# Expert blocks of 128 rows in place of 256 in a routed expert layer

### What does this kernel compute?

```python
def _expert(x, Wg, Wu, Wd):              # Wg, Wu: 256 x 128, Wd: 128 x 256
    return jax.nn.silu(x @ Wg.T) * (x @ Wu.T) @ Wd.T
shared = _expert(x, Wg_s, Wu_s, Wd_s)
logits = jnp.einsum('bsh,eh->bse', x, Wr) + rb
probs = jax.nn.sigmoid(logits)
scores, idx = jax.lax.top_k(probs, TOP_K)            # TOP_K = 2, E_ROUTED = 8
cw = (jax.nn.one_hot(idx, E_ROUTED) * scores[..., None]).sum(-2)
out = shared
for e in range(E_ROUTED):
    out = out + cw[..., e:e + 1] * _expert(x, Wg[e], Wu[e], Wd[e])
```

### Which lines change?

A block has 128 rows in place of 256, and there are 71 in place of 39 (9088 rows in place of 9984). Each block has one turn, two down matmuls, one result copy and one scatter, where it had two turns, four matmuls, two copies and two scatters. The 12 gate and up matmuls of a block stay 12, over 128 columns in place of 256; silu and product go over 256 columns in place of 512. The buffers stay eight and four, each half as large. The writing of the blank rows goes from two DMAs for each region to one, over the same regions; the spare rows behind each region are half as many.

```diff
-BLK, NB = 256, 39
+BLK, NB = 128, 71
@@ sync, attention: blank rows
-                for half in range(2):
-                    sp.dma_start(net.rows[first:first + repeats * BLK].rearrange("(n s p) c -> s p n c", s=2, p=P)[half],
-                                 blank[:, e % 2, half].unsqueeze(1).to_broadcast([P, repeats, ROW])).then_inc(blanks[e % 2], 16)
+                sp.dma_start(net.rows[first:first + repeats * BLK].rearrange("(n p) c -> p n c", p=P),
+                             blank[:, e % 2].unsqueeze(1).to_broadcast([P, repeats, ROW])).then_inc(blanks[e % 2], 16)
@@ sync, experts
-                    sp.wait_ge(scattered[(b - XS) % YS], 32 * ((b - XS) // YS + 1))
+                    sp.wait_ge(scattered[(b - XS) % YS], 16 * ((b - XS) // YS + 1))
                     sp.wait_ge(row_turned, b - XS + 1)
                 row = sp.value_load(table[0:1, 1, b:b + 1], min_val=0, max_val=ROWS - BLK)
-                sp.dma_start(xs[:, b % XS], net.rows[bass.ds(row, BLK), :].rearrange("(s p) c -> p s c", p=P)).then_inc(row_in[b % XS], 16)
+                sp.dma_start(xs[:, b % XS], net.rows[bass.ds(row, BLK), :]).then_inc(row_in[b % XS], 16)
@@ tensor: turn
-                for s in range(2):
-                    ins = nc.tensor.transpose(ps[:, XT[b % 2], s * P:(s + 1) * P], xs[:, b % XS, s, 0:P], net.ident[:])
-                ins.then_inc(row_turned, 1)
+                nc.tensor.transpose(ps[:, XT[b % 2], 0:P], xs[:, b % XS, 0:P], net.ident[:]).then_inc(row_turned, 1)
@@ tensor: down product
-                for s in range(2):
-                    for half in range(2):
-                        ins = nc.tensor.matmul(ps[:, DOWN[v % 2], s * P:(s + 1) * P], hid[:, u % 4, half * BLK + s * P:half * BLK + (s + 1) * P],
+                for half in range(2):
+                    ins = nc.tensor.matmul(ps[:, DOWN[v % 2], 0:P], hid[:, u % 4, half * BLK:(half + 1) * BLK],
@@ scalar: silu and result copy
-                nc.scalar.activation(gate[:, u % 2, :], ps[:, GATE[u % 2], :], ACT.Silu, scale=1.0 / WSCALE).then_inc(silu_done, 1)
+                nc.scalar.activation(gate[:, u % 2, 0:cols], ps[:, GATE[u % 2], 0:cols], ACT.Silu, scale=1.0 / WSCALE).then_inc(silu_done, 1)
-                    act.wait_ge(scattered[b % YS], 32 * (b // YS))
-                for s in range(2):
-                    ins = nc.scalar.activation(ys[:, b % YS, s, :], ps[:, DOWN[v % 2], s * P:(s + 1) * P], ACT.Copy,
-                                               scale=xs[:, b % XS, s, P + 1:P + 2])
-                ins.then_inc(down_out, 1)
+                    act.wait_ge(scattered[b % YS], 16 * (b // YS))
+                nc.scalar.activation(ys[:, b % YS, :], ps[:, DOWN[v % 2], 0:P], ACT.Copy, scale=xs[:, b % XS, P + 1:P + 2]).then_inc(down_out, 1)
@@ vector: product
-                nc.vector.tensor_tensor(hid[:, u % 4, :], gate[:, u % 2, :], ps[:, UP[u % 2], :], ALU.mult).then_inc(hid_done, 1)
+                nc.vector.tensor_tensor(hid[:, u % 4, 0:cols], gate[:, u % 2, 0:cols], ps[:, UP[u % 2], 0:cols], ALU.mult).then_inc(hid_done, 1)
@@ gpsimd: scatter
-                for s in range(2):
-                    nc.gpsimd.indirect_dma_start(out=yd, out_offset=bass.IndirectOffsetOnAxis(ap=xs[:, b % XS, s, P:P + 1].bitcast(U32), axis=0),
-                                                 in_=ys[:, b % YS, s, :], in_offset=None).then_inc(scattered[b % YS], 16)
+                nc.gpsimd.indirect_dma_start(out=yd, out_offset=bass.IndirectOffsetOnAxis(ap=xs[:, b % XS, P:P + 1].bitcast(U32), axis=0),
+                                             in_=ys[:, b % YS, :], in_offset=None).then_inc(scattered[b % YS], 16)
```

More of the change, by code:

```diff
@@ L68, in attentions @@
         x_all, c_all = net.x_all, net.c_all
-        raw2, blank = sb("raw2", [P, 2, WCOLS]), sb("blank", [P, 2, 2, ROW])
+        raw2, blank = sb("raw2", [P, 2, WCOLS]), sb("blank", [P, 2, ROW])
         xc_hi, xc_lo = sb("xc_hi", [P, 2, 2, P], F16), sb("xc_lo", [P, 2, 2, P], F16)
@@ L145, in _ @@
             for n in range(2):
-                sp.wait_ge(blanks[n], 32 * EXP)
+                sp.wait_ge(blanks[n], 16 * EXP)
         @block.tensor
@@ L507, in blank_rows @@
                 if e > 1:
-                    pool.wait_ge(blanks[e % 2], 32 * (e // 2))
-                nc.gpsimd.iota(blank[:, e % 2, :, P].bitcast(U32), pattern=[[P, 2]], base=2 * TOK + e * BLK, channel_multiplier=1)\
+                    pool.wait_ge(blanks[e % 2], 16 * (e // 2))
+                nc.gpsimd.iota(blank[:, e % 2, P:P + 1].bitcast(U32), pattern=[[0, 1]], base=2 * TOK + e * BLK, channel_multiplier=1)\
                     .then_inc(blank_at, 1)
@@ L574, in feed_and_experts @@
         below, ones = sb("below", [P, P], BF16), sb("ones", [P, P], BF16)
-        steps_of, n_of = sb("steps_of", [1, 16]), sb("n_of", [1, EXP])
-        over, blocks_of = sb("over", [1, EXP, 16]), sb("blocks_of", [1, EXP])
+        steps_of, n_of = sb("steps_of", [1, CAP // BLK]), sb("n_of", [1, EXP])
+        over, blocks_of = sb("over", [1, EXP, CAP // BLK]), sb("blocks_of", [1, EXP])
         upto, part, end = sb("upto", [1, EXP, EXP]), sb("part", [1, EXP, EXP]), sb("end", [1, EXP])
@@ L579, in feed_and_experts @@
         e_of, first_of, row_of, table = sb("e_of", [1, NB]), sb("first_of", [1, NB]), sb("row_of", [1, NB]), sb("table", [1, 2, NB], I32)
-        xs, ys = sb("xs", [P, XS, 2, ROW]), sb("ys", [P, YS, 2, P])
+        xs, ys = sb("xs", [P, XS, ROW]), sb("ys", [P, YS, P])
         xsT_hi, xsT_lo = sb("xsT_hi", [P, 2, BLK], F16), sb("xsT_lo", [P, 2, BLK], F16)
@@ L620, in _ @@
                 if b >= XS:
-                    sp.wait_ge(scattered[(b - XS) % YS], 32 * ((b - XS) // YS + 1))
+                    sp.wait_ge(scattered[(b - XS) % YS], 16 * ((b - XS) // YS + 1))
                     sp.wait_ge(row_turned, b - XS + 1)
                 row = sp.value_load(table[0:1, 1, b:b + 1], min_val=0, max_val=ROWS - BLK)
-                sp.dma_start(xs[:, b % XS], net.rows[bass.ds(row, BLK), :].rearrange("(s p) c -> p s c", p=P)).then_inc(row_in[b % XS], 16)
+                sp.dma_start(xs[:, b % XS], net.rows[bass.ds(row, BLK), :]).then_inc(row_in[b % XS], 16)
             for n in range(YS):
-                sp.wait_ge(scattered[n], 32 * len(range(n, NB, YS)))
+                sp.wait_ge(scattered[n], 16 * len(range(n, NB, YS)))
             y_view = yd[0:2 * TOK].rearrange("(j n p) d -> j p n d", j=2, p=P)
@@ L745, in block_down_product @@
                 pe.wait_ge(hid_done, u + 1)
-                for s in range(2):
-                    for half in range(2):
-                        ins = nc.tensor.matmul(ps[:, DOWN[v % 2], s * P:(s + 1) * P], hid[:, u % 4, half * BLK + s * P:half * BLK + (s + 1) * P],
-                                               net.wd[:, bass.ds(e, 1), half, :].rearrange("p o n -> p (o n)"),
-                                               start=(s == 0 and half == 0), stop=(half == 1), skip_group_check=True)
+                for half in range(2):
+                    ins = nc.tensor.matmul(ps[:, DOWN[v % 2], 0:P], hid[:, u % 4, half * BLK:(half + 1) * BLK],
+                                           net.wd[:, bass.ds(e, 1), half, :].rearrange("p o n -> p (o n)"),
+                                           start=(half == 0), stop=(half == 1), skip_group_check=True)
                 ins.then_inc(down_full, 1)
@@ L815, in exponential, with silu @@
                 nc.scalar.activation(e_neg[:], logit[:], ACT.Exp, scale=-1.0).then_inc(e_done, 1)
-            def silu(u):
+            def silu(u, cols=GT):
                 act.wait_ge(unit_full, u + 1)
@@ L855, in _ @@
                     row_high(b + 1)
-                silu(block_unit(b))
+                silu(block_unit(b), 2 * BLK)
                 if b > 0:
@@ L960, in block_table @@
                                                     op1=ALU.add), 1)
-                then(nc.vector.tensor_tensor(over[:], n_of[:].unsqueeze(2).to_broadcast([1, EXP, 16]),
-                                             steps_of[:].unsqueeze(1).to_broadcast([1, EXP, 16]), ALU.is_gt), 2)
+                then(nc.vector.tensor_tensor(over[:], n_of[:].unsqueeze(2).to_broadcast([1, EXP, CAP // BLK]),
+                                             steps_of[:].unsqueeze(1).to_broadcast([1, EXP, CAP // BLK]), ALU.is_gt), 2)
                 then(nc.vector.tensor_reduce(blocks_of[:], over[:], AX.X, ALU.add), 3)
@@ L975, in block_table, with product @@
                 nc.vector.tensor_scalar(table[:, 1, :], row_of[:], float(BLK), None, ALU.mult).then_inc(table_done, 1)
-            def product(u):
+            def product(u, cols=GT):
                 dve.wait_ge(silu_done, u + 1)
@@ L1030, in _ @@
                     row_low(b + 1)
-                product(block_unit(b))
+                product(block_unit(b), 2 * BLK)
                 if b == 0:
@@ L1052, in _ @@
```

(2 more changed lines are left out.)

### Where does the old version spend its time?

One profiled execution on the slowest core, in us unless ns is written; L12 is line 12 of the kernel. 1 busy time (PEld: TensorE's weight loads), 2 busy tenths in 40 slices (PEclk: granted clock), 3 DMA queues, 4 the chain that ended last, 5 costly groups with the idle time before them and its releaser, 6 DMA issues. The chain is left out here.

```text
span 959.2 us, 36089 instructions
## 1 busy us (share of the span) xinstructions
PE 807.2 (84%) x15682; PEld 684.2 (71%) x15682; DVE 599.0 (62%) x1402; ACT 542.1 (57%) x794; POOL 503.6 (52%) x816
## 2 busy tenths in 40 slices
PE   0999989999999999999999998555555554999993
PEld 0788778888889888888888987343333332899972
DVE  3478777877777777777767776134444447444436
ACT  2577667776777777777777776222222222366640
POOL 6655546556655545655655555314444446377760
PEclk9999999999999999999999999576666676999997
DMA  9709981021000000000000000000000000233429
GB/s 250 231 4 235 246 228 42 14 78 34 3 14 25 14 15 25 14 4 3 4 3 3 4 3 3 1 1 23 24 23 24 23 23 31 74 108 105 110 65 257
DMA packets 76604, 57.39 MB, mean 60 GB/s; under 512 B 4784, under 2 KB 70064, under 8 KB 76320
## 3 DMA queue, kind: packets, MB, share of 16 engines
q1 hardware_dynamic: 71248, 44.51, 17.6%
q0 software_dynamic: 5200, 10.57, 3.5%
HBM read 25.14 MB, written 29.92 MB: 57 GB/s over the span
## 5 line engine op out<-in xcount | busy, mean ns | idle before, releaser
L501 POOL TENSOR_TENSOR a_prob<-a_prob,a_rtotal 128x512 f32<-128x512 f32 x128 | 134.3, 1071 | 142.6 <-DVE a_rtotal L403 142.5
L407 DVE TENSOR_TENSOR a_o_lo<-a_pair,a_o_hi 128x1024 f16<-128x1024 f32 x64 | 78.4, 1225 | 89.3 <-ACT a_o_hi L322 89.3
L303 ACT ACTIVATE a_qT<-a_pair 128x1024 f32<-128x1024 f32 x64 | 65.6, 1025 | 108.1 <-PE a_pair L35 108.1
L313 ACT ACTIVATE a_prob<-a_prob 128x512 f32<-128x512 f32 x128 | 78.2, 630 | 37.0 <-DVE a_prob L393 36.9
L1083 POOL DMA_INDIRECT y_rows<-f_ys,f_xs x78 | 74.7, 958 | 36.8 <-issue 22.2
L241 PEld LDWEIGHTS a_pair<-a_pT,a_v 64*64 64x64 f32 x4096 | 66.7, 136 | 31.7 <-issue 31.6
L393 DVE TENSOR_TENSOR a_prob<-a_pair,a_top 128x512 f32<-128x512 f32 x128 | 82.4, 685 | 2.2
L390 DVE TENSOR_REDUCE a_top<-a_pair 128x16 f32<-128x1024 f32 x64 | 77.7, 1214 | 7.1 <-PE a_pair L218 7.1
L241 PE MATMUL a_pair<-a_pT,a_v 64*64 64x64 f32 x4096 | 75.7, 223 | 4.6 <-ACT a_pT L317 3.8
L398 DVE TENSOR_REDUCE a_total<-a_prob 128x16 f32<-128x1024 f32 x64 | 77.4, 1209 | 1.4 <-ACT a_prob L313 1.4
L218 PEld LDWEIGHTS a_pair<-a_kT,a_qT 64*64 64x64 f32 x4096 | 73.0, 135 | 6.1 <-issue 2.2
(11 more groups left out here) (223 smaller groups left out, 2684.9 us busy)
## 6 DMA issues: line engine op xcount, KB each, us to landing
rows<-a_blank SPq DMA_DIRECT2D x16, 1056.0 KB, 9.6
f_xs<-rows SPq DMA_DIRECT2D x39, 132.0 KB, 2.3
a_raw<-in_late SPq DMA_DIRECT2D x10, 256.0 KB, 2.8
x_gated<-in_x SPq DMA_DIRECT2D x4, 512.0 KB, 7.9
x_all<-y_rows SPq DMA_DIRECT2D x8, 256.0 KB, 5.1
c_all<-y_rows SPq DMA_DIRECT2D x8, 256.0 KB, 5.3
out<-x_gated SPq DMA_DIRECT2D x8, 256.0 KB, 2.5
y_rows<-f_ys,f_xs POOLq DMA_INDIRECT x78, 2.3
```

The source lines that it names most:

```text
L313: nc.scalar.activation(prob[:, n % 2, r], prob[:, n % 2, r], ACT.Exp, scale=SCALE).then_inc(exp_done, 1)
L407: nc.vector.tensor_tensor(o_lo[:].rearrange("p c b s -> p b c s"), pair[2].rearrange("p b (c s) -> p b c s", c=8), o_hi[:].rearrange("p c ...
L501: nc.gpsimd.tensor_tensor(p, p, rtotal[:, r].unsqueeze(2).to_broadcast([P, 8, S]), ALU.mult).then_inc(prob_done, 1)
```

### How long did it take before?

| | |
|---|---|
| median of 3 runs | 956.0 us (955.54 to 957.05) |
| the profiled execution | 961.0 us, span 959.2 us |
| PE busy, share of the span | 807.2 us, 84% |
| PEld | 684.2 us, 71% |
| DVE | 599.0 us, 62% |
| ACT | 542.1 us, 57% |
| POOL | 503.6 us, 52% |
| granted clock, 820 to 920 us | 1.00 |
| granted clock, 940 to 959.2 us | 0.68 |

### What happened to the run time?

Slower: a run takes 7.0% more time than it did.

The changed kernel takes 1022.75 us (median of 6 runs, 1018.32 to 1028.94), the kernel before 956.52 us on the same chip (954.52 to 958.34). The ratio is 1.0698, with a 95% interval of 1.0659 to 1.0738: 66 us slower, 7%.

A forecast was written before the change was run, and what follows sets the result against it. GpSimd's scatter queue was taken to set the end: 8.8 us from seven fewer scatters and a 1.5 us earlier start gave about 10 us, 946 us; row-buffer losses at 1.32 us a block made it 950 us, range 942 to 976.

The forecast's parts named there:

- the 1.32 of the forecast: Scatters on GpSimd: at 1.32 us a block the last starts near 924, 6 us earlier, and the kernel takes 950 us.
- The step that failed: TensorE's block of 128 rows: 12 x 0.056 plus half of 0.89 and half of 0.22, 1.23 us; 87 us for 71 blocks.
- The prediction's case for a slower kernel: TensorE's and SyncE's fixed work per block no longer hides: 1.6 us a block, 972 us; slower by over 0.2%: 0.32.
- no row shows these costs: Fixed work of a block: no profile row shows its costs, since at 2.42 us a block they are covered.
- Seven scatters fewer, 8.8 us: GpSimd's queue: 71 scatters in place of 78, at 1.26 us each, give 8.8 us.
- The loop over the row buffers: Row buffers refill after the scatter of eight blocks before lands: 8 to 10.5 us for six to eight blocks, 1.27 to 1.35 a block.
- The earlier first scatter, 1.5 us: First result scatter starts some 1.5 us earlier, since gates, turns and down product of a block are half as long.

### Why was the prediction wrong?

The prediction was 950 us with a range of 942 to 976. Measured were 1022.75 us, where the kernel before takes 956.52.

**The main cause.** For each block TensorE's queue reads the expert's number into a register, checks it, and computes its weight addresses with ten register instructions. At 256 rows the block's matmuls last 2.42 us and cover this: with all of it taken out of the kernel before, that kernel took 956.93 us, ratio 1.0000. At 128 rows the matmuls last 1.28 us and don't cover it: a scatter left every 2.27 us instead of the 1.32 of the forecast. With the ten arithmetic instructions a block taken out, the read kept, the changed kernel took 969.23 us, 53.5 less. With the read and its check gone as well, and constant addresses, it took 964.11 us, 58.6 less. The same work per block is now done 71 times in place of 39, on an engine whose matmuls no longer last long enough to hide it.

**The step that failed** was that TensorE needs 12 x 0.056 us plus half the old down product and half the old turn, 1.23 us a block. It took each matmul at its rate in the attention, where no register instruction stands between matmuls. The matmul rate was right: inside a group of three they follow after 0.06 us in the changed kernel. Without the extra instructions, and with twelve row buffers in place of eight, 13 blocks in a row took 1.28 us each; the 0.05 over 1.23 is the down product, which takes 0.50 and not half of 0.89. The Trainium skill, on the page TensorE: Matmul & The Clock Gate, section "Wait — 56ns, not 53.3ns?", has 55 to 56 ns for such matmuls back to back at the full clock, and the trace agrees, 20 starts in 1.06 us. What failed is the sum: the other instructions of the queue were no term in it, and with them the block took 2.27 us.

**The risk was named and undersized.** The prediction's case for a slower kernel said that the read, the register addresses, SyncE's row number and the waits might not hide, at 1.6 us a block and 972 us. That the fixed work would no longer hide was right, but the size was 2.27 us a block, the 1.6 was given without a working, and of what it named only the read is among the things that cost. The row number and the waits were still there in the run of 964.11 us, register addresses by themselves cost nothing that shows, and the arithmetic that computes them, the dearest part, was not named. The prediction also said that no row shows these costs. Rows did: the queue's instructions and their lengths stand in the trace of the kernel before, under the line of the read and of the matmuls, for instance:

```profile
L775 PEldq TENSOR_LOAD <-f_table x17: 297/300/518, 859.9 to 898.7; - x17
L775 PEldq FUSED_REGOPS  x17: 151/151/151, 860.4 to 899.1; - x17
L775 PEldq SEQ_ASSERT  x17: 18/18/18, 860.6 to 899.3; - x17
...
L748 PEldq FUSED_REGOPS  x32: 46/46/46, 862.1 to 898.5; - x32
...
L33 PEldq FUSED_REGOPS  x66: 46/46/46, 860.9 to 899.8; - x66
...
L35 PEldq ALU_OP  x66: 32/32/36, 861.1 to 900.0; - x66
```

With 0.40 us of arithmetic and 0.47 us for read and check, 0.87 us of each block's queue time could be read there, against a block of 1.23. If none of it hides, an estimate from these rows is 1.23 + 0.87 = 2.10 us a block, near the 2.27 measured. For the read, the Trainium skill, on the page DMA: Bandwidth & Descriptors, section "Latency and other measured facts", gives a floor of about 600 ns for a tensor load; here one lasts 0.30 us, and the measurement decides.

**Seven scatters fewer, 8.8 us.** The price of a scatter was right: 958 ns each, every 1.26 us when GpSimd has work. But GpSimd wasn't the one to wait for any more, and the scatters spread over 159.0 us instead of 97.2. With TensorE's queue emptied and twelve row buffers the scatters took 91.3 us, 5.9 less than before, and even there TensorE's 1.28 us, and not GpSimd's 1.26, set the pace for most of them.

**The loop over the row buffers.** A buffer is loaded again only when an earlier scatter has landed, and this was put at 8 to 10.5 us for six to eight blocks, or 1.27 to 1.35 us a block. The second figure doesn't follow from the first: 8 us over six blocks is 1.33 and 10.5 over eight is 1.31, while the other two pairs give 1.00 and 1.75. Without the queue's extra work a scatter came every 1.41 us with eight buffers and every 1.30 with twelve (964.11 and 955.17 us), so the loop was real, a little undersized, and in the changed kernel itself no wait of TensorE for a row load shows from 860 to 960 us.

**The earlier first scatter, 1.5 us.** From the last routed row to the first scatter it was 14.3 us before and 13.6 after, so 0.7 of it came; with the queue's extra work taken out it was 13.2, so 1.1.

**A later start, put at nothing.** In the profiled executions the first row was sent 6.4 us later than before. The six executions with blocks of 128 rows sent it between 657.4 and 665.3 us (the five latest from 661.5 on), the two with 256 at 656.7 and 658.9. So a part of this varies with the execution, but the rest may belong to the change: the blank rows are written within the attention, and from the first to the last of these writes it was 141 to 148 us in all six and 137 in both others. Whether the joined writing of the blank rows is the cause wasn't tried and stays open. The best run with 128 rows (955.17 us) has such a later start as well, its first row sent at 662.2 us.

**What stays open.** The ten arithmetic instructions last 0.40 us by the trace and cost 0.75 us a block when added to the read (53.5 us / 71). The trace shows where a block of 2.21 us is longer than the matmuls' 1.23: 0.31 in the gates and ups, whose groups of three start every 0.24 us instead of every 0.17, 0.26 in the down product, 0.19 in the turn and 0.20 ahead of it. That the read no longer hides because the arithmetic keeps the queue from getting ahead of the matmuls fits these rows, but no run shows it. The arithmetic wasn't tried without the read, so the split into 53.5 and 4.9 us holds for taking away the arithmetic first.

### What carries over to other kernels?

Work per block that doesn't shrink with the block (reading an index, checking it, address arithmetic) belongs in the sum of the engine that executes it, beside the matmuls: count the queue's own instructions from the trace and add up their durations. That this sum is shorter than the matmul time of the smaller block is not enough: here 0.87 us beside 1.28 us of matmuls gave a block of 2.27, nearly their sum, while beside 2.42 us it cost nothing. Compare it group by group, between two register computations (0.24 us of queue beside 0.17 of matmuls here). A busy share of 100% of an engine, as TensorE had from 840 to 920 us before, says nothing of how much its queue has to spare. When two engines are nearly level, halving a block for the sake of one (here 7 of 78 scatters) helps only if every per-block cost on the other stays hidden.

### What did the runs show that was not expected?

- Two additions to one queue don't cost what they last. Read and check (0.47 us) added to a queue of plain matmuls cost 0.14 us a block where nothing else stalls (1.42 against 1.28 us), and 0.07 on average in the kernel with eight row buffers; ten register instructions (0.40 us) on top of them cost 0.75.
- A matmul whose weight address stands in a register is as fast as one with a constant address: 963.57 against 964.11 us without the read, 969.23 against 968.99 with it. Computing the address is what costs.
